# Graph attention on eight cores: pointer row loaded to one partition, value bias loaded together with the value weights

## The edit

The input `ptr` goes to one partition, and the tiles made from it (`ptr_drawn`, `ptr_same`, `path`) have one partition too; the 128-fold copy is loaded only in the general branch, which the drawn input does not enter. On the host, `bv` is repeated 128 times and laid behind the value weights, so that each partition has 3 rows of 256 floats; one DMA loads them, and the users of `bv` wait for it.

```diff
-        WvT = sb("WvT", [P, KD, D])
-        bv_bc = sb("bv_bc", [P, D])
+        wv_sb = sb("wv_sb", [P, KD + 1, D])
+        WvT, bv_bc = wv_sb[:, 0:KD, :], wv_sb[:, KD, :]
...
-        ptr_row = sb("ptr_row", [P, NG], I32)
-        ptr_drawn = sb("ptr_drawn", [P, NG], I32)
-        ptr_same = sb("ptr_same", [P, NG])
-        path = sb("path", [P, 1], I32)
+        ptr_row = sb("ptr_row", [1, NG], I32)
+        ptr_drawn = sb("ptr_drawn", [1, NG], I32)
+        ptr_same = sb("ptr_same", [1, NG])
+        path = sb("path", [1, 1], I32)
...
-            sp.dma_start(WvT[:], wv_t).then_inc(wv_in, 16)
-            sp.dma_start(bv_bc[:], bv.rearrange("(a d) -> a d", a=1).broadcast_to([P, D])
-                         ).then_inc(bv_in, 16)
+            sp.dma_start(wv_sb[:], wv_t).then_inc(wv_in, 16)
...
-            act.dma_start(ptr_row[:], ptr.rearrange("(a d) -> a d", a=1).broadcast_to([P, NG])
-                          ).then_inc(ptr_in, 16)
+            act.dma_start(ptr_row[:], ptr.rearrange("(a d) -> a d", a=1)).then_inc(ptr_in, 16)
...
                 act.dma_start(g_x, x_rest).then_inc(g_loaded, 16)
+                act.dma_start(g_ptr_id[:], ptr.rearrange("(a d) -> a d", a=1).broadcast_to([P, NG])
+                              ).then_inc(g_loaded, 16)
...
-    wv_t = tiles(np.ascontiguousarray(Wv.T))
+    wv_t = np.ascontiguousarray(np.concatenate(
+        [tiles(np.ascontiguousarray(Wv.T)), np.broadcast_to(bv, (P, 1, D))], axis=1))
```

More of the change, by code:

```diff
@@ L34, with build_program @@
 I32 = mybir.dt.int32
-def build_program(nc, ptr, prep, wv_t, bv, x_keys, x_own, x_rest, adj, row_ids, key_ids, out):
+def build_program(nc, ptr, prep, wv_t, x_keys, x_own, x_rest, adj, row_ids, key_ids, out):
     NG = ptr.shape[0]
@@ L176, in build_program @@
             g_ptr = sb("g_ptr", [P, NG], to=general)
+            g_ptr_id = sb("g_ptr_id", [P, NG], I32, to=general)
             g_bound = sb("g_bound", [P, 1], to=general)
@@ L194, in build_program @@
         wv_in = sem("wv_in")
-        bv_in = sem("bv_in")
         adj_in = [sem(f"adj_in{c}") for c in range(NC)]
@@ L421, in add_bias @@
                     pool.wait_ge(own_in, 16)
-                    pool.wait_ge(bv_in, 16)
+                    pool.wait_ge(wv_in, 16)
                     pool.wait_ge(sum_step[0], 8)
                     for t in range(BT - 1):
-                        pool.tensor_scalar(out_sb[:, t, :], bv_bc[:], in_part[:, t:t + 1], None, ALU.mult
+                        pool.tensor_scalar(out_sb[:, t, :], bv_bc, in_part[:, t:t + 1], None, ALU.mult
                                            ).then_inc(bias_step[t], 1)
@@ L586, in weigh_bias @@
                 def weigh_bias(t):
-                    act.wait_ge(bv_in, 16)
+                    act.wait_ge(wv_in, 16)
                     act.wait_ge(sum_step[0], 8)
-                    act.activation(out_sb[:, t, :], bv_bc[:], ACT.Copy, scale=in_part[:, t:t + 1]
+                    act.activation(out_sb[:, t, :], bv_bc, ACT.Copy, scale=in_part[:, t:t + 1]
                                    ).then_inc(bias_step[t], 1)
@@ L832, in add_bias @@
                     dve.wait_ge(y_psum[i], 1)
-                    dve.wait_ge(bv_in, 16)
+                    dve.wait_ge(wv_in, 16)
                     dve.wait_ge(sum_step[i // BT], 1)
-                    dve.scalar_tensor_tensor(out=out_sb[:, i, :], in0=bv_bc[:], scalar=in_raw[:, i:i + 1],
+                    dve.scalar_tensor_tensor(out=out_sb[:, i, :], in0=bv_bc, scalar=in_raw[:, i:i + 1],
                                              in1=bank, op0=ALU.mult, op1=ALU.add).then_inc(biased[i - BT], 1)
@@ L924, in _ @@
             with dve.Else():
-                dve.wait_ge(g_loaded, 3 * 16)
-                dve.tensor_copy(g_ptr[:], ptr_row[:])
+                dve.wait_ge(g_loaded, 4 * 16)
+                dve.tensor_copy(g_ptr[:], g_ptr_id[:])
                 dve.memset(g_graph[:], 0.0)
@@ L1010, in _ @@
                                            ALU.mult))
-                    step(dve.scalar_tensor_tensor(out=xo[:, i, :], in0=bv_bc[:],
+                    step(dve.scalar_tensor_tensor(out=xo[:, i, :], in0=bv_bc,
                                                   scalar=in_part[:, i:i + 1], in1=xo[:, i, :],
@@ L1318 @@
             "wv_t": wv_t,
-            "bv": bv,
             "x_keys": tiles(xs[:H]),
```

## The program it belongs to

```python
# x [4096, 256], adj [4096, 4096], ptr [33], Wq/Wk/Wv [256, 256], bq/bk/bv [256]
h = maximum(layernorm(x), 0)
query, key, value = h @ Wq.T + bq, h @ Wk.T + bk, h @ Wv.T + bv
graph_id = searchsorted(ptr, arange(4096), side='right') - 1
mask = graph_id[:, None] == graph_id[None, :]
a = where(mask, query @ key.T / sqrt(256), 0)
scores = (a + adj + adj) * where(mask, 1, -1000000.0)
out = x + (softmax(scores) * mask) @ value
```

## The kernel as it stood

| what | value |
|---|---|
| time of the slowest core, median of 3 runs | 68.93 us |
| span of the profiled execution (core 2, the slowest) | 68.8 us |
| spans of cores 0 to 7 | 63.1, 66.1, 68.8, 65.0, 65.1, 66.9, 66.4, 62.3 us |
| PE, DVE, ACT, POOL busy | 53.2, 47.0, 40.5, 33.5 us |
| queue q1 (SyncE's loads and stores) | 3824 packets, 12.46 MB, 59.7% of 16 engines |
| queue q10 (holds the load of `ptr`) | 144 packets, 0.02 MB, 0.2% of 16 engines |
| load of `ptr`, issue to landing | 8.8 us |
| loads of the value weights and of `bv`, issued at 14.6 and 15.8 us, to landing | 16.5 and 18.7 us |
| first product from `prep` (line 1032) starts, cores 0, 1, 2, 4, 5, 6, 7 | 8.82, 9.60, 11.90, 8.09, 9.87, 8.66, 9.21 us |

### Its profile

One profiled execution on the slowest core, in us unless ns is written; L12 is line 12 of the kernel. 1 busy time (PEld: TensorE's weight loads), 2 busy tenths in 40 slices (PEclk: granted clock), 3 DMA queues, 4 the chain that ended last, 5 costly groups with the idle time before them and its releaser, 6 DMA issues.

```text
span 68.8 us, 992 instructions; the slowest of 8 cores (62.3 to 68.8 us)
## 1 busy us (share of the span) xinstructions
PE 53.2 (77%) x278; PEld 45.6 (66%) x278; DVE 47.0 (68%) x148; ACT 40.5 (59%) x80; POOL 33.5 (49%) x58
## 2 busy tenths in 40 slices
PE   0991000999999899999999969999999999991000
PEld 0990000879878596888778848898989999880000
DVE  4400025899430998999796989999989998788000
ACT  0000007247925948976948999999799999802000
POOL 5000000577898208997680095999889000854000
PEclk9999999999999999999999999999999999999955
DMA  0688799999999999868999999510000000002340
GB/s 0 128 114 141 150 279 332 289 363 392 318 320 354 350 349 309 204 121 190 301 310 329 338 348 386 214 43 0 10 0 0 0 0 0 0 10 54 110 160 5
DMA packets 3978, 12.59 MB, mean 183 GB/s; under 512 B 512, under 2 KB 1152, under 8 KB 3200
## 3 DMA queue, kind: packets, MB, share of 16 engines
q1 hardware_dynamic: 3824, 12.46, 59.7%
q10 hardware_dynamic: 144, 0.02, 0.2%
HBM read 11.95 MB, written 0.52 MB: 181 GB/s over the span
## 4 chain that ended last, share of the span: by engine, by line
PE 50%; DMA 16%; ACT 11%; DVE 5%; POOL 4%; issue 4%; SPq 1%; DVEq 0%; POOLq 0%; ACTq 0%
DMA prep_sb<-prep 16%; PE score_bank L1088 11%; PE turn_bank L1139 8%; PE query_bank L1077 7%; PE score_bank L1083 6%; ACT adj_sb L568 6%; PE turn_bank L1064 6%; PE score_bank L1032 6%; PE turn_bank L1119 3%; PE small_bank L1041 2%; POOL xo L429 2%; POOL out_sb L425 1%; PE small_bank L1175 1%; ACT Q_hi L552 1%; ACT diag L573 1%
## 5 line engine op out<-in xcount | busy, mean ns | idle before, releaser
L760 DVE TENSOR_SCALAR_CACHE_REDUCE adj_sb<-adj_sb 128x1024 f32<-128x1024 f32 (+1 forms) x8 | 14.0, 1745 | 0.0
L568 ACT ACTIVATE adj_sb<-adj_sb,off_bound 128x1024 f32<-128x1024 f32 (+1 forms) x8 | 12.6, 1576 | 0.0
L381 POOL TENSOR_TENSOR rstd<-var_eps,half 128x2 f32<-128x2 f32 (+1 forms) x6 | 5.2, 874 | 14.9 <-DVE minus_mean L718 14.9
L1139 PE MATMUL turn_bank<-PT,xk 128*128 128x256 f32 x40 | 9.6, 382 | 0.6 <-DVE PT L858 0.6
L1032 PE MATMUL score_bank<-prep_sb 128*128 128x256 f32 x8 | 3.8, 654 | 6.4 <-DMA prep_sb<-prep 6.4
L1139 PEld LDWEIGHTS turn_bank<-PT,xk 128*128 128x128 f32 x40 | 7.2, 190 | 1.6 <-DVE PT L858 0.8
L521 ACT ACT_TABLE_LOAD x1 | 1.3, 1283 | 10.8 <-DVE path L699 10.8
L1032 PEld LDWEIGHTS score_bank<-prep_sb 128*128 128x128 f32 x8 | 2.5, 332 | 7.3 <-DMA prep_sb<-prep 6.7
L521 ACT ACTIVATE xk<-xk,shift,rstd 128x256 f32<-128x256 f32 x11 | 6.1, 606 | 1.6 <-POOL shift L385 1.6
L704 DVE BATCH_NORM_STATS2 moments<-xk 128x6 f32<-128x256 f32 x16 | 5.7, 414 | 1.2 <-issue 1.0
L748 DVE CUSTOM_DVE_ANT_0 adj_sb<-score_bank,adj_sb 128x512 f32<-128x512 f32 x8 | 5.5, 686 | 1.1 <-PE score_bank L1088 1.1
(11 more groups left out here) (115 smaller groups left out, 128.1 us busy)
## 6 DMA issues: line engine op xcount, KB each, us to landing
adj_sb<-adj SPq DMA_DIRECT2D x6, 1024.0 KB, 24.0
adj_sb<-adj SPq DMA_DIRECT2D x4, 512.0 KB, 13.3
xk<-x_keys SPq DMA_DIRECT2D x3, 512.0 KB, 10.3
prep_sb<-prep SPq DMA_DIRECT2D x1, 514.0 KB, 10.7
xk<-x_keys SPq DMA_DIRECT2D x2, 256.0 KB, 9.3
xo<-x_own SPq DMA_DIRECT2D x1, 512.0 KB, 11.5
out<-out_sb SPq DMA_DIRECT2D x4, 128.0 KB, 3.2
WvT<-wv_t SPq DMA_DIRECT2D x1, 256.0 KB, 16.5
```

What stands on the lines that cost most here:

```text
L381: pool.tensor_tensor(rstd[:, s], var_eps[:, s], half[:, 0:1].broadcast_to([P, len(t)]), ALU.pow).then_inc(rstd_ready, 1)
L568: act.activation(s, s, ACT.Exp, bias=off_bound[:, t:t + 1], scale=-OFF_SCALE, accum_out=sums[:, t, n:n + 1]).then_inc(off_summed[t], 1)
L760: dve.tensor_scalar(a, a, 1.0, None, ALU.mult, ALU.min, accum_out=off_min[:, i, k:k + 1]).then_inc(off_done[i], 1)
L1139: last = pe.matmul(acc_bank[i][:, 0:BW], a[:, k, cols(i)], b[:, k * BW:(k + 1) * BW], start=(p == 0 and k == 0), stop=(p == PAIRS - 1 and ...
```

## Forecast, written ahead of the run

The prediction took core 2 to set the time, its chain beginning with the load of `prep` and then running gapless on TensorE. Only an earlier `prep` counted: 68.93 - 0.3 = 68.6 us, range 66.9 to 69.3 us.

## On the chip

Run time went down by 4.8%.

The changed kernel takes 65.44 us (median of 4 runs, 64.71 to 66.07) against 69.03 us of the kernel before beside it: ratio 0.9521, 95% interval 0.9371 to 0.9671. The medians themselves give 0.948, and the two lower times of the changed kernel, 64.71 and 65.00 us (64.86 on the mean), 0.94; both lie in the interval.

The account below looks back on a forecast made before the run.

Parts of the forecast that it names:

- Core 2 sets the time, and its chain begins with `prep`: Core 2's waits begin with the load of `prep`, landing at 11.85 us; TensorE then works without a gap.
- The earlier branch itself is worth nothing on that core: On core 2, earlier `ptr` gains nothing: the two normalised tiles were ready 1.17 us before TensorE came to them.
- `prep` lands 0.1 to 0.4 us earlier: Start of the load queue: without nearly all 144 packets on `ptr`'s queue, `prep` and all of core 2 move earlier.
- One load for the value weights and `bv` is worth 0.1 us at most: Joined load: same bytes, used 58 us into the span, saves one issue of 0.5 us; the queue stays full.
- The next core would set the end at 66.9 us: If `prep` came on core 2 as on the others, the next core would end last, at 66.9 us.
- The slower side: Shuffled start of loads brings `prep` later on one core with a slow query product: 69.4 us; chance of slower 0.22.

## Review

### Why the prediction was wrong

**The main cause.** Both removed loads read one memory address 128 times, and while they run, the loads behind them get a fraction of the rate on most cores: 63 and 75 GB/s at the start on one core with `ptr` loaded so, and down to 96 GB/s at 28 to 30 us with `bv`. With `ptr` on one partition and `bv` in a load of its own, the kernel took 67.59 us (ratio 0.9752) when `bv` came from one address, and 65.91 us (0.9522, the ratio of the whole change) when it came from 128 addresses in the same packets and bytes. With `bv` joined to the value weights, and `ptr` on 128 partitions read from 128 addresses instead of one, the kernel went from 68.44 to 66.90 us.

**Core 2 sets the time, and its chain begins with `prep`: right for the execution profiled, too narrow for the time.** When the product from `prep` started 5.05 us earlier there, the first scores came 6.3 us earlier, 1.45 us of it by a faster query product (8 matmuls of line 1077, 1.99 instead of 3.44 us), and the span fell by 6.0 us. But in the four times of 68.64 to 69.58 us taken beside the experiments, the longest core of the kernel before was core 5, 1, 2 or 3, with spans of 66.8 to 67.7 us, not 68.8. And after the change the chain of core 2 runs through the load queue, to last rows of `adj` that land at 39.72 us.

**The earlier branch itself is worth nothing on that core: neither confirmed nor shown wrong.** No run changes the branch alone. With the branch early (`ptr` at 2.77 us) but the old 128-fold copy of `ptr` added behind it, unread, the changed kernel took 67.64 us, 2.8 us above the changed kernel, so an early branch did not save it. With a copy from 128 addresses the kernel took 66.37 us when nothing waited for the copy and 66.90 us when the branch did, in different sets; that leaves the branch 0.5 us at most. Only in the trace of the kernel with the loads joined and `ptr` left as it was did the chain of the slowest core begin with `ptr`, at 9.38 us, which again was its late landing.

**`prep` lands 0.1 to 0.4 us earlier: the step that failed.** It was priced by the busy share of the queue of `ptr`, 0.2% of the span or 0.14 us an engine. The cost of that load is not in its own packets' time but in what the others lose meanwhile. The page before had the sign of it: 128, 114, 141 and 150 GB/s in slices 2 to 5, at busy shares of 0.6 to 0.8, where the stream later does 320 and more, and a load of 16.5 KB that took 8.8 us. `prep` in fact landed 5.1 us earlier on core 2 (5.6 instead of 10.7 us after issue), and 5.1 to 6.1 us after issue on all cores instead of 6.5 to 10.7. (The other cores were said to have their `prep` 2 to 3.8 us before core 2; core 3 had it 4.2 us before, its product starting at 7.71 us.)

**One load for the value weights and `bv` is worth 0.1 us at most: failed in the same way.** Bytes, an issue of 0.5 us and a late use were counted, and the trough at 28 to 34 us in the page before was not looked into. With `ptr` already on one partition, joining the two loads took the ratio from 0.9752 to 0.9521, 2.4% or 1.6 us. On core 5, 0.95 MB were missing between 26 and 34 us, 2.8 us of the stream. What makes `bv` costly is not when it is used but who is queued behind it: the last rows of `adj`, which land at 42.28 to 43.56 us on the five of the eight cores whose last chain they start.

**The next core would set the end at 66.9 us: failed as a bound.** It took the other cores as fixed. All their loads sat behind the same two copies, and core 5 went from 66.9 to 62.9 us. It also set a span beside a time: with the 1.8 to 1.9 us that lie between the longest span and the time in all 43 executions whose spans are on record, a core of 66.9 us stands for 68.7 us.

**The slower side**, a late `prep` on one core (69.4 us, just outside the range given), did not come about with the change, but did where a copy stayed in front: with the loads joined and `ptr` left as it was, `prep` landed latest on cores 0, 3, 4 and 6 (9.2 to 9.7 us after issue), where the trace before had cores 1, 2 and 5 as the latest (8.4 to 10.7). So the late core changed from one kernel or execution to another.

### What to carry to other kernels

Where one row is to lie in all partitions, a load that reads its address 128 times can be dear in a load stream, however few its bytes (here 1.3 to 1.5 us of kernel time for 16.5 KB, 1.7 us for 128 KB); lay the copies out in memory, or load one partition where one is enough. Price a load by the rate that the others have while it runs: a trough in the GB/s line, at a busy share of 0.3 to 0.95 here, and a small load with a long time to landing, are its marks. When a load stream is full and its end starts the last chain, a hole in it is paid for: on core 5, 2.8 us of stream were missing and the span was 4.0 us longer. And before one core is taken to set the time, see whether the profiled execution is one of the typical ones: its longest span here did not fit the median.

### What was not expected of the hardware

The cost of reading one address 128 times: 16.5 KB of `ptr` took 4.7 to 8.8 us from issue to landing, and 3.4 to 4.5 us from 128 addresses; around the load of `bv`'s 128 KB the engines were busy as little as 0.32 of the time on one core (94 GB/s). It is not the same on every core: before, cores 0 and 7 showed no trough, and with `ptr` alone changed four cores did not. Whether the reads wait on one another in the memory or on the way to it, and whether the cores disturb each other there, no run here shows.

The first eight matmuls of the query product took 1.97 to 1.99 us on some cores and 3.4 to 3.8 us on others. That costs about 1.5 us on the core that meets it (3.44 against 1.99 us on core 2). Before, cores 2 and 6 were slow, and after, none. Each of the six kernels of the experiments had two to four slow cores, 18 in all. On ten of the 20 the granted clock was 0.50, the lower of the two levels of TensorE's clock, while the product ran, as on core 6 of the kernel with `bv` in a load of its own from 128 addresses (3.70 us from 12.20 us, the clock at 0.50 from 9 to 15 us). On the other ten it is recorded as 1.00, as on core 2 before (18 to 22 us) and on core 0 with an unread copy of `ptr` from 128 addresses (14 to 18 us). What made those slow stays open: `prep` landed 6.8 us after issue on cores 3 and 6 of that kernel too, and only core 6 was slow. That no core was slow in the changed kernel's profile is part of its shorter spans, and no run shows that the change brought it about.
